# Cross-attention with a butterfly feed-forward on one core: prologue in smaller pieces, GpSimd's k pieces moved forward, and a reordered tail

**Profiler page.** How to read it: one execution, slowest core, us unless ns; L and a number is a source line. 1 busy time by engine, 2 the same in 40 slices (tenths; PEclk the granted TensorE clock), 3 DMA queues, 4 the chain that set the end, 5 groups by cost and what they waited for, 6 DMA issues and landing times.

```text
span 231.0 us, 4687 instructions
## 1 busy us (share of the span) xinstructions
PE 191.6 (83%) x1834; PEld 144.7 (63%) x1834; DVE 143.9 (62%) x299; ACT 121.1 (52%) x230; POOL 127.9 (55%) x109
## 2 busy tenths in 40 slices
PE   0880289866997989989989899876998699999995
PEld 0440066643675766857758567554867378899995
DVE  3647915584665867958868589791796734854111
ACT  1152115443576586567765766767657308995000
POOL 0249910898499798998989939900018419300000
PEclk9997559996799999999999999998899959999999
DMA  6999900999993450732526208000000000000111
GB/s 194 322 335 217 305 7 1 204 161 212 313 190 93 110 131 22 170 88 65 123 72 162 53 13 194 1 3 4 0 3 1 0 0 4 0 0 23 48 45 45
DMA packets 14850, 22.74 MB, mean 98 GB/s; under 512 B 2178, under 2 KB 12804, under 8 KB 14532
## 3 DMA queue, kind: packets, MB, share of 16 engines
q1 hardware_dynamic: 13842, 19.72, 35.9%
q10 hardware_dynamic: 978, 2.65, 3.2%
HBM read 8.87 MB, written 0.92 MB: 42 GB/s over the span
## 4 chain that ended last, share of the span: by engine, by line
PE 46%; DVE 19%; POOL 17%; DMA 8%; ACT 4%; issue 4%; DVEq 1%; SPq 0%; ACTq 0%
PE psum L539 9%; PE psum L557 9%; PE psum L273 8%; DMA kst<-k_part 6%; DVE negmax L786 5%; PE psum L294 5%; POOL tmp L1135 4%; POOL xnT L1134 4%; POOL k_part L1093 4%; DVE xn L762 4%; PE psum L311 3%; PE psum L283 3%; POOL u_sb L1137 3%; DMA ctx_sb<-in_ctx 2%; PE psum L343 2%
## 5 line engine op out<-in xcount | busy, mean ns | idle before, releaser
L786 DVE TENSOR_REDUCE negmax<-psum 112x2 f32<-112x750 f32 x64 | 57.3, 928 | 17.9 <-PE psum L294 15.8
L672 ACT ACTIVATE probs<-psum 128x448 f32<-128x448 f32 (+1 forms) x96 | 49.3, 543 | 17.9 <-PE psum L311 15.1
L294 PE MATMUL psum<-kst,qst 96*112 96x375 bf16 x128 | 30.6, 333 | 6.9 <-DMA kst<-k_part 4.9
L273 PE MATMUL psum<-ctx_sb,wk_sb 96*128 96x375 f32 (+1 forms) x64 | 27.5, 565 | 8.4 <-DMA ctx_sb<-in_ctx 6.7
L311 PE MATMUL psum<-qst,kst 112*128 112x112 bf16 x384 | 32.2, 218 | 2.4 <-ACT probs L672 2.1
L311 PEld LDWEIGHTS psum<-qst,kst 112*128 112x128 bf16 x384 | 24.1, 100 | 15.8 <-issue 4.8
L1093 POOL TENSOR_TENSOR k_part<-k_rest,k_part 128x375 bf16<-128x375 f32 x16 | 13.9, 872 | 27.3 <-ACT k_part L594 27.3
L324 PE MATMUL psum<-probs,v_sb 128*17 128x113 f32 (+1 forms) x768 | 25.8, 266 | 0.2
L283 PE MATMUL psum<-wv_sb,ctx_sb 96*128 96x256 f32 (+3 forms) x96 | 24.8, 400 | 0.1
L539 PE MATMUL psum<-x1T,wup 128*128 128x512 f32 (+1 forms) x96 | 23.0, 397 | 1.3 <-DVE x1T L1034 1.3
L273 PEld LDWEIGHTS psum<-ctx_sb,wk_sb 96*128 96x128 f32 (+1 forms) x64 | 13.4, 223 | 15.2 <-issue 11.8
(11 more groups left out here) (99 smaller groups left out, 316.7 us busy)
## 6 DMA issues: line engine op xcount, KB each, us to landing
kst<-k_part SPq DMA_DIRECT2D x48, 192.0 KB, 3.6
qst<-q_all SPq DMA_DIRECT2D x12, 224.0 KB, 5.7
ctx_sb<-in_ctx SPq DMA_DIRECT2D x8, 281.2 KB, 4.5
wexp_sb<-in_wexp ACTq DMA_DIRECT2D x1, 1028.0 KB, 11.8
wcon_sb<-in_wcon SPq DMA_DIRECT2D x1, 1024.0 KB, 7.0
table<-in_fu ACTq DMA_DIRECT2D x1, 1016.0 KB, 9.4
table<-in_fd SPq DMA_DIRECT2D x1, 1016.0 KB, 10.2
out<-x_sb SPq DMA_DIRECT2D x7, 128.0 KB, 1.7
```

Of the source, the lines that this page charges most:

```text
L273: last = mm(psum[:, bank, 0:NKV], wk_sb[0:k, kc, mg, :], ctx_sb[b % 3][0:k, kc, :], start=(kc == 0), stop=(kc == 1))
L294: last = mm(psum[0:NQ, MAXB[p % 2] + m, 0:NKV], qst[0:SROW, h, b * NQ:(b + 1) * NQ], kst[0:SROW, b % 3, h, 0:NKV], start=True, stop=True)
L672: af(probs[0:m, s % 6, :, 0:NQ], block_of_scores(s)[0:m], ACT.Exp).then_inc(S["exp_done"], 1)
L786: dve.tensor_reduce(negmax[:, 2 * p:2 * p + 2, 0], psum[0:NQ, bank:bank + 2, 0:NKV], AX.X, ALU.max, negate=True).then_inc(S["s_done"], 1)
```

**Starting point.**

- time, median of 3: 231.26 us (230.98 to 232.2)
- the profiled execution: its own time, its span: 232.83 us, 231.0 us
- busy: TensorE, its weight loads, VectorE, ScalarE, GpSimd: 191.6, 144.7, 143.9, 121.1, 127.9 us
- chain that ended last, by engine: PE 46%, DVE 19%, POOL 17%, DMA 8%, ACT 4%, issue 4%
- HBM read, written: 8.87 MB, 0.92 MB

**Computes.**

```python
def xattn(query, key_value):                       # query = layernorm(x), no weights
    q = (query @ Wq + bq); k = (key_value @ Wk + bk); v = (key_value @ Wv + bv)   # 16 heads of 16
    attn = clip(einsum('bhqd,bhkd->bhqk', q, k) * D**-0.5, -10000, 10000)
    attn = softmax(attn)
    attn = where(any(isnan(attn)), 1.0 / Nkv, attn)
    return einsum('bhqk,bhkd->bqhd', attn, v).reshape(B, Nq, Cq) @ Wo + bo

def ffn(x):
    h = butterfly(x @ W_exp + b_exp, up_weights)   # 256 -> 1024, 10 stages
    h = butterfly(gelu(h + up_bias), down_weights) # 10 stages
    return h @ W_con + b_con + down_bias           # 1024 -> 256

x = x + xattn(layernorm(x), ctx)
x = x + ffn(layernorm(x))
```

**Modification.** Prologue: the first x load and the first layernorm group are 2 tiles instead of 4; q is projected and cut in three pieces of 2, 3 and 3 batches instead of two of 4, with the rest kept in PSUM instead of `q32`; GpSimd takes the square roots of all tiles before the k pieces and begins `low_stages` only when all tiles are normalized; batch 1's k and v and the last q piece stand between the score pairs of batch 0; the load of `wexp` is issued behind the stacks of k and of the first q piece. In `high_stage` the second k piece stands two operations further ahead. Last step: the four `turn_up` calls stand at its head and its middle ones go away. Tail: the NaN sum comes from the exponentials' own accumulators, halves are 3 and 4 tiles, each token tile has a PSUM bank, VectorE normalizes tiles 0 to 2 and ScalarE the others.

```diff
+HALVES = [(0, 3), (3, 4)]
+FIRST_LN = [(0, 2), (2, 5)]
+X_TILES = [(0, 1), (2, 3), (4, 5), (6,)]
+Q_TOKENS = [(0, 2), (2, 3), (5, 3)]
 FULL = 6
 
...
@@ SyncE, prologue
                     if Q_PART[s] == part:
-                        sp.dma_start(qst[s:SROW:SLOTS, :, first * NQ:last * NQ],
-                                     q_part[part][:, :, first * NQ:last * NQ]).then_inc(q_in[n], 16)
+                        sp.dma_start(qst[s:SROW:SLOTS, :, first:last],
+                                     q_part[part][:, :, first:last]).then_inc(q_in[n], 16)
             def stack_k(b, part):
                 slot = b % 3
@@ -199,28 +208,30 @@
...
 
-            sp.dma_start(x_sb[:, 0:4, :], x[:, 0:4, :]).then_inc(S["x_in0"], 16)
+            sp.dma_start(x_sb[:, 0:2, :], x[:, 0:2, :]).then_inc(S["x_in0"], 16)
             load_ctx(0)
-            sp.dma_start(x_sb[:, 4:TILES, :], x[:, 4:TILES, :]).then_inc(S["x_in1"], 16)
+            sp.dma_start(x_sb[:, 2:TILES, :], x[:, 2:TILES, :]).then_inc(S["x_in1"], 16)
             load_ctx(1)
-            sp.dma_start(wv_sb[0:KC, :, :], wv[0:KC]).then_inc(S["wv_in"], 16)
-            sp.dma_start(wv_sb[KC:KC + 1, 1, :], wv[KC:KC + 1, 1]).then_inc(S["wv_in"], 16)
 
             sp.wait_ge(S["dve_set"], 1)
             sp.wait_ge(S["kh_done"], 2)
             stack_k(0, 0)
             sp.wait_ge(S["km_done"], 2)
             stack_k(0, 1)
+            sp.wait_ge(S["qh_done"], 2)
+            stack_q(0, 0)
             sp.wait_ge(S["kl_done"], 2)
             stack_k(0, 2)
-            sp.wait_ge(S["qh_done"], 2)
-            stack_q(0, 0, 4, 0)
             sp.wait_ge(S["qm_done"], 2)
-            stack_q(0, 0, 4, 1)
+            stack_q(0, 1)
             sp.wait_ge(S["ql_done"], 2)
-            stack_q(0, 0, 4, 2)
+            stack_q(0, 2)
+            sp.dma_start(wexp_sb[:, :, :], wexp).then_inc(S["wexp_in"], 16)
...
@@ TensorE, prologue
             def project_q(n):
 
-                half, mg = n // 2, n % 2
+                (b, k), mg = Q_TOKENS[n // 2], n % 2
                 for kc in range(2):
-                    last = mm(psum[:, [4, 5, 0, 1][n], 0:448], wq_sb[:, kc, mg, :],
-                              xnT[:, kc, 448 * half:448 * half + 448], start=(kc == 0), stop=(kc == 1))
+                    last = mm(psum[:, RINGB[mg], 0:k * NQ], wq_sb[:, kc, mg, :],
+                              xnT[:, kc, b * NQ:(b + k) * NQ], start=(kc == 0), stop=(kc == 1))
                 last.then_inc(S["q_ready"], 1)
...
             project_k(0, 0, JB)
-            project_k(0, 1, 3)
             pe.wait_ge(S["ident_in"], 16)
             transpose_x(0)
-            transpose_x(1)
+            project_k(0, 1, 3)
             pe.wait_ge(S["wq_in"], 32)
-            pe.wait_ge(S["xt_done"], 2)
+            pe.wait_ge(S["xt_done"], 1)
             project_q(0)
             project_q(1)
+            transpose_x(1)
             transpose_x(2)
+            pe.wait_ge(S["wv_in"], 32)
+            pe.wait_ge(S["k_done"], 1)
+            project_v(0, (0, 1), JB)
+            transpose_x(3)
             pe.wait_ge(S["k_done"], 2)
-            transpose_x(3)
-            pe.wait_ge(S["wv_in"], 32)
-            project_v(0, (0, 1), JB)
-            pe.wait_ge(S["xt_done"], 4)
+            project_v(0, (2,), 3)
+            pe.wait_ge(S["xt_done"], 3)
+            pe.wait_ge(S["ql_done"], 1)
             project_q(2)
+            pe.wait_ge(S["ql_done"], 2)
             project_q(3)
             pe.wait_ge(ctx_in[1], 16)
-            project_k(1, 0, 2)
-            project_k(1, 1, 3)
             pe.wait_ge(S["v_done"], 1)
-            project_v(0, (2,), JB)
-            pe.wait_ge(S["qr_done"], 2)
-            project_v(1, (0, 1), 5)
-            pe.wait_ge(S["v_done"], 2)
-            project_v(1, (2,), JB)
+            project_k(1, 0, JB)
 
             pe.wait_ge(S["q_in0"], 16 * SLOTS)
             pe.wait_ge(kst_in[0], 16 * SLOTS)
-            pe.wait_ge(S["qr_done"], 4)
-            for p in range(8):
-                if p == 1:
-                    pe.wait_ge(S["k_done"], 4)
-                score_pair(0, p)
-                if p == 2:
-                    pe.wait_ge(S["wexp_in"], 16)
-                    pe.wait_ge(S["low_up"], LOW - 1)
-                    pe.wait_ge(S["v_done"], 3)
-                if 2 <= p < 6:
-                    low_up(2 * (p - 2))
-                    low_up(2 * (p - 2) + 1)
+            pe.wait_ge(S["xt_done"], 4)
+            pe.wait_ge(S["v_done"], 2)
+            score_pair(0, 0)
+            score_pair(0, 1)
+            pe.wait_ge(S["k_done"], 3)
+            project_k(1, 1, JB)
+            score_pair(0, 2)
+            pe.wait_ge(S["ql_done"], 3)
+            project_q(4)
+            score_pair(0, 3)
+            pe.wait_ge(S["ql_done"], 4)
+            project_q(5)
+            score_pair(0, 4)
+            pe.wait_ge(S["k_done"], 4)
+            project_v(1, (0, 1), JB)
+            score_pair(0, 5)
+            score_pair(0, 6)
+            pe.wait_ge(S["v_done"], 3)
+            project_v(1, (2,), JB)
+            pe.wait_ge(S["wexp_in"], 16)
+            pe.wait_ge(S["low_up"], LOW - 1)
+            pe.wait_ge(S["ql_done"], 6)
+            low_up(0)
+            low_up(1)
+            score_pair(0, 7)
             pe.wait_ge(S["identb_in"], 16)
             pe.wait_ge(S["v_done"], 4)
+            for j in range(2, J):
+                low_up(j)
             transpose_maxima(0)
             pe.wait_ge(S["u_done"], J)
             pe.wait_ge(S["sel_done"], 2)
@@ TensorE, last step
                 pair(0)
                 pair(1)
+                if not more:
+                    turn_up(0)
+                    turn_up(1)
...
                 pair(3)
+                if not more:
+                    turn_up(2)
                 scores_t(b, 2)
+                if not more:
+                    turn_up(3)
...
@@ TensorE, tail
-            for n in range(3):
+            low_down(0)
+            pe.wait_ge(S["nan_step"], 2)
+            pe.wait_ge(S["o_taken"], NB + 1)
+            mm(psum[0:1, OB, 0:1], isnan[:, :], ones[:, :], start=True, stop=True).then_inc(S["nan_ready"], 1)
+            for n in range(1, 4):
                 low_down(n)
-
-            pe.wait_ge(S["nan_step"], 2)
-            mm(psum[0:1, OUTB[0], 0:1], isnan[:, :], ones[:, :], start=True, stop=True).then_inc(S["nan_ready"], 1)
-            low_down(3)
 
             def project_out(t):
                 if t == 0:
                     pe.wait_ge(S["patched"], 1)
-                if t >= 2:
-                    pe.wait_ge(S["x1_done"], t - 1)
+                if t >= 4:
+                    pe.wait_ge(S["wdn_whole"], t - 3)
                 for g in range(2):
-                    last = mm(psum[:, OUTB[t % 2], 0:C], o_n[:, g, NQ + t * P:NQ + (t + 1) * P], wo_sb[:, g, :],
+                    last = mm(psum[:, token_bank(t), 0:C], o_n[:, g, NQ + t * P:NQ + (t + 1) * P], wo_sb[:, g, :],
                               start=(g == 0), stop=(g == 1))
...
-            for t in range(TILES - 1):
+            for t in range(5):
                 project_out(t)
-            for t in range(4):
-                transpose_ln(t)
-            pe.wait_ge(S["w_free"], 4)
+            transpose_ln(0)
+            transpose_ln(1)
+            project_out(5)
+            transpose_ln(2)
+            project_out(6)
+            pe.wait_ge(S["wdn_whole"], 4)
+            hidden(0, between={2: lambda: transpose_ln(3), 3: lambda: transpose_ln(4), 4: lambda: transpose_ln(5),
+                               5: lambda: transpose_ln(6)})
+            hidden(1)
             pe.wait_ge(S["wdn_cut"], 4)
-            hidden(0, between={0: lambda: project_out(6), 2: lambda: transpose_ln(4), 3: lambda: transpose_ln(5),
-                               4: lambda: transpose_ln(6)})
-            hidden(1)
             for t in range(TILES):
                 contract(t)
...
@@ ScalarE: prologue, last step, tail
             k_high(0, JB)
+            copy_x(0)
+            k_mid(0)
             k_high(1, 3)
-            copy_x(0)
+            act.wait_ge(S["wq_in"], 32)
+            q_high(0)
+            k_mid(1)
+            q_high(1)
+            q_mid(0)
+            q_mid(1)
             copy_x(1)
-            k_mid(0)
-            k_mid(1)
-            act.wait_ge(S["wq_in"], 32)
-            for n in range(2):
-                q_high(n)
-                q_mid(n)
             copy_x(2)
-            copy_x(3)
             act.wait_ge(S["dve_set"], 1)
             copy_v(0, (0, 1), JB)
-            for n in range(2, 4):
-                q_high(n)
-                q_mid(n)
+            copy_x(3)
+            copy_v(1, (2,), 3)
+            q_high(2)
+            q_high(3)
+            q_mid(2)
+            q_mid(3)
             act.wait_ge(kst_in[0], 16 * SLOTS)
-            k_high(2, 2)
-            k_high(3, 3)
-            copy_v(1, (2,), JB)
+            k_high(2, JB)
             k_mid(2)
+            k_high(3, JB)
```

(196 more changed lines are left out.)

94 lines of the change are left out of this document (43 added, 51 removed).

**Effect.** The change makes the kernel faster: 221.16 us (median of 10 executions, 218.06 to 225.59) against 232.43 us (10 executions on the same chips), a ratio of 0.95 with a 95% interval from 0.9446 to 0.9553. The profiled executions have spans of 231.0 us before and 217.9 us after. Executions of one kernel spread by some us, so times are medians of all of them and ratios are taken from the faster ones alone, and where the profiled execution was the longest of its five (the normalizations alone, 227.57 us, and the two parts together, 222.08 us) only the prologue is read from the trace.

What follows compares the result with a forecast made beforehand. The prediction took the prologue before step 0, steps of about 15 us and the tail behind the exponentials to set the end: 231.3 - 11 (step 0) - 2 (steps) - 4 (tail) = 214 us, range 207 to 223.

Steps and rivals of the forecast that it cites:

- Three normalizations beside GpSimd cost 8.13 us, and taking them away removes about 7 us.: Prologue: three VectorE normalizations, 2.7 us each, run beside GpSimd's low stages and selectors; holding those stages back saves about 7 us.
- The change holds the low stages back until all tiles are normalized.: Prologue: GpSimd's low stages wait for all normalizations, which was to remove about 7 us.
- The smaller pieces start the pairs earlier, but the work returns between the pairs; step 0 comes 11 us earlier.: Prologue: smaller q piece and moved k, v work advance the score pairs; that work returns between them; step 0 about 11 us earlier.
- GpSimd's first high stage starts only some 4 us earlier, the second k piece's move pays for that and shortens the wait for the stacks, 2 us together.: Steps: late selectors delay batch 2's k pieces; moving the second k piece past two products of about 1.9 us compensates; gain 2 us.
- Its way to slower: GpSimd's late selectors hold k stacks to old times, losing the prologue's gain in step 1; longer low-clock tail; 234 us; slower 0.03.
- Step 0 and the steps together, 13 us less.: Prologue and steps: the forecast's 11 us for an earlier step 0 and 2 us for the steps, taken together.
- VectorE's chain of maxima allows little less than 15 us a step.: Steps: VectorE's own chain of maxima keeps each step near 15 us, limiting the gain from shorter stack waits.
- The NaN test leaves the path, hidden starts after three tiles, the low clock shrinks: 4 us.: Tail: 1.12 us NaN test leaves the path, hidden starts after 3 tiles not 4, low-clock breaks shrink; about 4 us.

Runs made afterwards that it cites:

- the normalizations alone: The kernel before with only the last three tiles' statistics and normalizations put ahead of GpSimd's low stages: 223.1 us, ratio 0.9573.
- the two parts together: The kernel before with the normalizations ahead of GpSimd's low stages plus the change's last step and tail: 216.54 us, ratio 0.9281.

**Why the prediction was right or wrong.**

The direction was right, and the measured 221.16 us lies inside the range of 207 to 223 us, but 7 us above the 214 us called likeliest; 1.1 us of this is the kernel before, 232.43 us where the sum began with 231.3 us. The main cause of the gain is the order of the normalizations: with this edit alone (the last three tiles normalized before GpSimd's low stages) the kernel took 223.1 us beside 233.2 us, a ratio of 0.9573 (0.9475 to 0.9671). The last step and the tail alone brought 1.9%. Together the two took 216.54 us where the whole change, beside it, took 219.24 us.

- *Three normalizations beside GpSimd cost 8.13 us, and taking them away removes about 7 us.* The mechanism was right, the size too small: 10 us. The trace shows two parts of it. The three fell from 8.13 to 1.63 us, 6.5 us; and they no longer stand behind the cuts of q in VectorE's list, so they started at 14.03 instead of 21.65 us. How the 10 us divide between the two was not separated. The price of 2.7 us each is a wait, not work: the same instruction took 0.35 us before GpSimd's stages had begun, and the last of the three began at 26.9 us and ended at 29.8 us, as GpSimd's second copy did (26.9 to 29.6 us). The Trainium skill ("SBUF — State Buffer", section "Who interferes with whom") says that VectorE and GpSimd share a pair of ports, which one instruction holds to its end, and names `tensor_scalar` among the forms that can take it; the trace agrees, with 2.7 us beside GpSimd and 0.35 us without.
- *The change holds the low stages back until all tiles are normalized.* The added wait held nothing: in the trace after, the last normalization ends at 14.56 us and the low stages begin at 16.46 us, behind the low part of k, which is 1.1 us earlier than before (17.53 us). The order in both lists did the work.
- *The smaller pieces start the pairs earlier, but the work returns between the pairs; step 0 comes 11 us earlier.* Right in kind: with the normalizations alone the first pair starts at 32.18 us and step 0's projection at 43.85 us; with the whole change at 23.41 and 42.37 us. Of 8.8 us, 1.5 are left, and in three other traces with this prologue, where step 0's projection starts at 43.62 to 44.33 us, nothing. Against the kernel before it came 10.4 to 12.4 us earlier. That this fits 11 us is in part luck: the sum took 7 us for the normalizations and so some 4 us for the pieces, and measured were 10.9 us and at most 1.5 us.
- *GpSimd's first high stage starts only some 4 us earlier, the second k piece's move pays for that and shortens the wait for the stacks, 2 us together.* This step failed. The first high stage started 7.2 us earlier (35.72 against 42.93 us), and the last k stack of batch 2 was issued 14.9 us earlier (53.59 against 68.45 us). But it took 9.80 us to land, where its like took 3.26 us before, and the head of step 1 came only 8.3 us earlier: instead of 2 us more, 4.1 us of the lead at step 0 went. The prediction looked at who makes the stack, GpSimd, and not at what carries it. Its way to slower, that the stacks hold the lead back in step 1, came true in part, by the queues and not by GpSimd. The 1 MB table of the down matrix had been issued at 44.47 us, 3.8 us ahead of the first of these stacks, where it was 9.1 us before. With that table and the small loads behind it issued later, and nothing else changed, step 1's first pair started 5.7 us earlier and the kernel took 213.85 us. With the k piece put back to its old place the time was 220.95 us, the same: in the time the move is worth nothing as the queues stand.
- *Step 0 and the steps together, 13 us less.* Measured up to the exponentials behind the last row of maxima: 7.0 us with the whole change, 13.1 us with the table later. So the wait for the stack at step 1, with the slow products behind it, is what the sum lacked.
- *VectorE's chain of maxima allows little less than 15 us a step.* Right for the steps behind step 1: 14.8 us after, 15.0 us before. Step 1 itself took 16.7 us instead of 14.9 us: behind a pause of 8.26 us its first eight products ran at a granted clock of 0.50 and took 4.00 us, where step 2's took 2.14 us. With the table later it still took 16.3 us, though the clock was 1.00: there two products on VectorE, beside GpSimd in both kernels, took 2.85 us instead of 1.64 us, which is 1.2 us of the 1.5 us over a later step.
- *The NaN test leaves the path, hidden starts after three tiles, the low clock shrinks: 4 us.* Right: the last step and the tail alone measured 1.9% (0.9 to 2.9%), 4.4 us, and the stretch itself became 6.1 us shorter in the trace. What each of its parts brought was not separated. In both kernels with the new tail the granted clock is 1.00 through the hidden layer; before, it was 0.87 there, with 0.62 from 182 to 190 us, which is the lower level of 1.2 GHz for part of that time. TensorE had been busy 7.15 of 9.43 us in the stretch ahead, with the new tail 7.41 of 8.90 us. Why the clock fell in the one and not in the other was not tried.

That the queues are fuller with the whole change shows in stacks issued at the same moment: the last k stack of batch 2, issued at 57.54 us with the normalizations alone, took 3.36 us to land; issued at 57.52 us in the whole change with the k piece put back, it took 6.31 us. Why they are fuller can be read, but was not tried by itself. The 1 MB `wexp` load is issued at 21.49 us instead of 4.28 us. Windows of the kernel after (last three numbers: granted clock, DMA share, GB/s):

```profile
12.00:18.00 6.00, 5.10 (x27) 3.64 (x26) 4.24 (x10) 3.11 (x8) 3.24 (x7) 1.00 0.63 175
18.00:24.00 6.00, 4.21 (x14) 2.46 (x15) 2.61 (x5) 3.56 (x9) 4.06 (x3) 0.96 0.85 205
...
60.00:66.00 6.00, 2.56 (x7) 1.70 (x8) 1.65 (x2) 0.00 (x0) 4.02 (x2) 0.50 0.30 72
```

and of the kernel with the normalizations alone:

```profile
12.00:18.00 6.00, 5.17 (x24) 3.35 (x23) 3.85 (x9) 2.84 (x7) 3.18 (x6) 1.00 0.85 272
18.00:24.00 6.00, 3.90 (x10) 1.94 (x9) 2.42 (x3) 2.87 (x6) 5.55 (x6) 0.80 0.99 252
```

From 12 to 24 us the whole change moves 97 and 47 GB/s less, 0.86 MB in all (97 and 47 times 6 us), and probably this comes back as backlog when the stacks need the queues; from 24 to 60 us its DMA share is never under 0.98. The smaller pieces add 1,632 packets for the same 22.74 MB (16,482 against 14,850). What share each of these has stays open.

**What to carry to other kernels.**

Look for an instruction whose mean time differs between two stretches of the same trace: the factor of 8 here was one engine's wait for another, and moving three instructions ahead in two lists was worth more than the rest of the change. When a prologue is shortened, ask what the first steps then find in the DMA queues: work that starts 12 us earlier meets the bulk loads that used to be nearly over by then, so a load that is needed only much later belongs behind the stacks that the next step waits for. A piece handed over earlier is worth little while the transfer behind it waits its turn.

**What the runs showed of the hardware.**

- A float32 `tensor_scalar` of 128x256 on VectorE took 0.35 us alone and 2.7 us beside a GpSimd product of 2.6 us and two GpSimd copies of 2.7 us; reading PSUM, two `pair_max` took 1.7 us beside GpSimd's high stages and with GpSimd idle.
- Two-input instructions on VectorE, both inputs in SBUF, waited too: two products of 128x128 took 1.65 us beside GpSimd's high stages and 0.49 us once GpSimd was idle, and the NaN comparison of 128x1 took 1.12 us beside GpSimd before and 0.16 us after.
- An exponential with an accumulator on ScalarE is followed by a separate read of 0.19 us; the last step has twelve of these reads, and its stretch still became 1.6 us shorter.
- With the DMA engines at a share of 0.98 or more up to 60 us, the landing of a 192 KB stack was set by the queue: issued at 53.59 us it took 9.80 us, and issued 3.9 us later it landed 0.4 us later.
- Behind a pause of 8.26 us TensorE's granted clock was 0.50 for the next 4.00 us of work; where the same products came without a pause it was 1.00.
